# First attention: row maxima taken per score bank, two orders of work changed, one weight split moved into batch 0

### What is the reference?

```python
def _L0_xattn_ref(text, features, Wq, bq, Wk, bk):
    Q = jnp.einsum('btx,dx->btd', text, Wq) + bq
    K = jnp.einsum('bpx,dx->bpd', features, Wk) + bk
    scores = jnp.einsum('btd,bpd->btp', Q, K) * scale
    attn = jax.nn.softmax(scores, axis=-1)
    return jnp.einsum('btp,bpd->btd', attn, features)
...
    k = (hidden_states @ Wk).reshape(b, kv_len, N_KV_HEADS, HEAD_DIM)
    v = (hidden_states @ Wv).reshape(b, kv_len, N_KV_HEADS, HEAD_DIM)
...
x = x + _L0_xattn_ref(_layernorm(x, axis=-1), ctx_4096, ...)
x = x + _L0_ffn_ref(_layernorm(x, axis=-1), ...)
x = x + _L1_xattn_ref(_layernorm(x, axis=-1), ctx_4096, ...)
x = x + _L1_ffn_ref(_layernorm(x, axis=-1), ...)
```

### What was edited?

It does four things. The scores signal each bank, and the maxima of three of the four banks are taken as each comes, between other work. In ScalarE's and VectorE's programs a group of transposed probabilities now comes ahead of a weight piece, and the addition of the first query tile's result to x comes ahead of piece 12. In the preparation the context tiles are converted between the parts of the matrix m, and the split of Wk1 comes later. The split of Wv1 leaves the preparation and is done at the start of batch 0, with its own buffer and semaphores.

```diff
         @block.scalar                                  # in prepare
...
             act.wait_ge(s_id, 1)
-            context_hi(0)
+            context_hi(0, 1, 2, 3)
             for i in range(DC):
                 act.wait_ge(s_m, i + 1)
                 nc.scalar.activation(M["m"][:, 0, i, :], ps[:, i, :], ACT.Copy, scale=1.0 / SW).then_inc(s_mh, 1)
-            context_hi(1)
+                context_hi(4 + 2 * i, 5 + 2 * i)
+            context_hi(12)
             weight_hi(2)
-            context_hi(2)
-            context_hi(3)
-            weight_hi(3)
...
         @block.vector                                  # in prepare
             weight_lo(1)
-            context_lo(0)
+            context_lo(0, 1, 2, 3)
             for i in range(DC):
                 dve.wait_ge(s_mh, i + 1)
                 nc.vector.scalar_tensor_tensor(M["m"][:, 1, i, :], ps[:, i, :], 1.0 / SW, M["m"][:, 0, i, :],
                                                ALU.mult, ALU.subtract).then_inc(s_ml, 1)
-            context_lo(1)
+                context_lo(4 + 2 * i, 5 + 2 * i)
+            context_lo(12)
             dve.wait_ge(s_xin, 16)
             layer_norm_stats(nc, dve, Chain(dve, s_ch), K, M["stats"], s_var, s_pow, range(NT))
             weight_lo(2)
-            context_lo(2)
-            context_lo(3)
             normalised_tokens(nc, K, M, 0)
...
-            weight_lo(3)
...
         # attention0, ScalarE, one batch
                 for g in range(NG):
+                    probs_hi(b, 0, (g,))
                     weights_hi(b, 4 + g)
-                    probs_hi(b, 0, (g,))
...
                 for g in range(NG):
+                    probs_hi(b, 1, (g,))
                     weights_hi(b, 8 + g)
-                    probs_hi(b, 1, (g,))
...
+            act.wait_ge(M["wv_loaded"], 16)
+            nc.scalar.activation(K["wv"][:, 0], M["wv_raw"][:, :, :], ACT.Copy, scale=SW).then_inc(wv_hi, 1)
             with act.Fori(0, NB - 1) as b:
...
         # attention0, VectorE
+            def maximum(b, q, j):
+                dve.wait_ge(s_ready, 4 * (b * QT + q) + j + 1)
+                return nc.vector.reduce_max(mx[:, q, j:j + 1], ps[:, j, 0:CUT0[j][1]], AX.X)
+
             def bias(b, q, h, chain):
-                dve.wait_ge(s_ready, b * QT + q + 1)
-                for j, (o, w) in enumerate(CUT0):
-                    last = nc.vector.reduce_max(mx[:, q, j:j + 1], ps[:, j, 0:w], AX.X)
-                chain(last)
+                chain(maximum(b, q, 3))
                 keys_lo(b, h, (0,))
...
+                maximum(b, 0, 0)
                 weights_lo(b, 2)
+                maximum(b, 0, 1)
                 weights_lo(b, 3)
+                maximum(b, 0, 2)
                 bias(b, 0, 2, chain)
                 keys_lo(b, 2, (1, 2, 3))
                 magnitudes(b, 0)
                 for g in range(NG):
+                    if g < NG - 1:
+                        maximum(b, 1, g)
+                    probs_lo(b, 0, (g,))
                     weights_lo(b, 4 + g)
-                    probs_lo(b, 0, (g,))
                 row_sum(b, 0, chain)
                 bias(b, 1, 3, chain)
                 keys_lo(b, 3, (1, 2, 3))
                 for g in range(NG):
+                    probs_lo(b, 1, (g,))
                     weights_lo(b, 8 + g)
-                    probs_lo(b, 1, (g,))
+                attended(b, 0)
+                weights_lo(b, 12)
                 magnitudes(b, 1)
-                weights_lo(b, 12)
                 weights_lo(b, 13)
-                attended(b, 0)
                 row_sum(b, 1, chain)
...
+            dve.wait_ge(wv_hi, 1)
+            lo(K["wv"][:, 1].rearrange("p c n -> p (c n)"), M["wv_raw"][:, :, :].rearrange("p c n -> p (c n)"), SW,
+               K["wv"][:, 0].rearrange("p c n -> p (c n)"), wv_lo)
...
         # attention0, TensorE: scores, and ahead of the first value tile
-                if j == 3:
                     last.then_inc(s_ready, 1)
...
                 attend(b, 1, range(KT0), out)
+                pe.wait_ge(wv_lo, 1)
```

More of the change, by code:

```diff
@@ L136, in build @@
                 "turned": [a.enter_context(nc.semaphore(f"ctx_turned{j}")) for j in range(len(CUT0))],
+                "wv_raw": a.enter_context(nc.sbuf_tensor("wv_raw", [128, DC, 512], fp32)),
+                "wv_loaded": a.enter_context(nc.semaphore("wv_loaded")),
                 "xln": a.enter_context(nc.sbuf_tensor("xln0", [128, QT, D], fp32)),
@@ L208, in sem @@
             return c.enter_context(nc.semaphore(name))
-        raw = sb("w_raw", [128, 4, DC, 512], fp32)
+        raw = sb("w_raw", [128, 3, DC, 512], fp32)
         spl = sb("w_spl", [128, 2, 2, DC, 512], fp16)
@@ L213, in prepare @@
         wb32 = sb("wb32", [128, DC], fp32)
-        s_w = [sem(f"p_w{i}") for i in range(4)]
+        s_w = [sem(f"p_w{i}") for i in range(3)]
         s_var, s_pow, s_ch = sem("p_var"), sem("p_pow"), sem("p_ch")
@@ L218, in prepare @@
         block = c.enter_context(nc.Block())
-        weights = (Wq0, Wk0, Wk1, Wv1)
+        weights = (Wq0, Wk0, Wk1)
         @block.sync
@@ L249, in weight_hi, with context_hi @@
             def weight_hi(i):
-                dst = (spl[:, 0, 0], spl[:, 1, 0], K["wk"][:, 0], K["wv"][:, 0])[i]
+                dst = (spl[:, 0, 0], spl[:, 1, 0], K["wk"][:, 0])[i]
                 act.wait_ge(s_w[i], 16)
                 nc.scalar.activation(dst, raw[:, i], ACT.Copy, scale=SW).then_inc(s_hi, 1)
-            def context_hi(cut):
-                act.wait_ge(M["loaded"][cut], 16)
-                for kt in CUT_TILES[cut]:
+            def context_hi(*tiles):
+                for kt in tiles:
+                    if kt % 4 == 0:
+                        act.wait_ge(M["loaded"][kt // 4], 16)
                     natural_hi(nc, M, kt)
@@ L261, in _ @@
             act.dma_start(K["x"][:, :, :], x.rearrange("b (q p) d -> p (b q) d", p=128)).then_inc(s_xin, 16)
-            for i in (2, 3):
-                act.dma_start(raw[:, i], weights[i].rearrange("(c p) n -> p c n", p=128)).then_inc(s_w[i], 16)
+            act.dma_start(raw[:, 2], weights[2].rearrange("(c p) n -> p c n", p=128)).then_inc(s_w[2], 16)
+            act.dma_start(M["wv_raw"][:, :, :], Wv1.rearrange("(c p) n -> p c n", p=128)).then_inc(M["wv_loaded"], 16)
             act.wait_ge(s_id, 1)
-            context_hi(0)
+            context_hi(0, 1, 2, 3)
             for i in range(DC):
@@ L279, in weight_lo @@
                 hi, lo = ((spl[:, 0, 0], spl[:, 0, 1]), (spl[:, 1, 0], spl[:, 1, 1]),
-                          (K["wk"][:, 0], K["wk"][:, 1]), (K["wv"][:, 0], K["wv"][:, 1]))[i]
+                          (K["wk"][:, 0], K["wk"][:, 1]))[i]
                 dve.wait_ge(s_hi, i + 1)
@@ L284, in weight_lo, with context_lo @@
                                                ALU.mult, ALU.subtract).then_inc(s_lo, 1)
-            def context_lo(cut):
-                for kt in CUT_TILES[cut]:
+            def context_lo(*tiles):
+                for kt in tiles:
                     dve.wait_ge(M["nat_hi"], kt + 1)
@@ L393, in attention0 @@
         k_stored, v_stored = [sem(f"k_stored{i}") for i in range(2)], sem("v_stored")
+        wv_hi, wv_lo = sem("wv_hi"), sem("wv_lo")
         w_hi, w_lo, padded = sem("w_hi"), sem("w_lo"), sem("padded")
```

### What did one profiled run look like?

One profiled execution on the slowest core, in us unless ns is written; L12 is line 12 of the kernel. 1 busy time (PEld: TensorE's weight loads), 2 busy tenths in 40 slices (PEclk: granted clock), 3 DMA queues, 4 the chain that ended last, 5 costly groups with the idle time before them and its releaser, 6 DMA issues. The chain is left out here.

```text
span 2444.8 us, 41379 instructions
## 1 busy us (share of the span) xinstructions
PE 2258.7 (92%) x15248; PEld 1462.6 (60%) x15248; DVE 1777.0 (73%) x2743; ACT 1367.7 (56%) x2091; POOL 10.5 (0%) x20
## 2 busy tenths in 40 slices
PE   6999999975859999999899999999999989999978
PEld 3444444433337676776667676676666657667655
DVE  4454545448758887888788888788878878888866
ACT  3333333314446666666566666566666666666641
POOL 0000000000000000000000000000000000000000
PEclk8999999996979999999999999999999999999999
DMA  7566666542058999999999999999999998999981
GB/s 227 184 163 220 172 226 172 175 162 106 0 152 167 182 162 174 165 190 201 176 189 150 184 166 199 201 159 189 170 161 181 193 200 166 176 179 164 161 140 37
DMA packets 1133315, 411.96 MB, mean 169 GB/s; under 512 B 1074258, under 2 KB 1076306, under 8 KB 1132626
## 3 DMA queue, kind: packets, MB, share of 16 engines
q1 hardware_dynamic: 1111554, 371.77, 76.3%
q10 hardware_dynamic: 21584, 37.76, 4.6%
HBM read 98.52 MB, written 45.63 MB: 59 GB/s over the span
## 5 line engine op out<-in xcount | busy, mean ns | idle before, releaser
L1329 ACT ACTIVATE weights<-ps,row_max 128x1024 f32<-128x1024 f32 (+1 forms) x512 | 525.0, 1030 | 425.7 <-DVE row_max L1400 425.6
L1398 DVE TENSOR_REDUCE row_max<-ps 128x1 f32<-128x1024 f32 (+1 forms) x512 | 552.2, 1119 | 220.6 <-PE ps L59 208.2
L1379 DVE SCALAR_TENSOR_TENSOR weights<-weights,row_sum 128x1857 f16<-128x1857 f32 x256 | 549.9, 2148 | 27.1 <-ACT weights L1335 27.1
L1335 ACT ACTIVATE weights<-weights,row_sum 128x1857 f16<-128x1857 f32 x256 | 472.9, 1847 | 125.9 <-DMA weightsT<-weights 79.4
L57 PE MATMUL ps<-weightsT,values 128*128 128x256 f16 (+1 forms) x1920 | 523.6, 273 | 1.5 <-issue 1.5
L58 PE MATMUL ps<-weightsT,values 128*128 128x256 f16 (+1 forms) x1920 | 523.2, 272 | 0.3 <-issue 0.3
L59 PE MATMUL ps<-weightsT,values 128*128 128x256 f16 (+1 forms) x1920 | 523.3, 273 | 0.0
L57 PE MATMUL ps<-keys,qT 128*128 128x512 f16 (+1 forms) x1024 | 373.3, 365 | 35.7 <-ACT weights L1329 27.4
L58 PE MATMUL ps<-keys,qT 128*128 128x512 f16 (+1 forms) x1024 | 372.3, 364 | 0.0
L59 PE MATMUL ps<-keys,qT 128*128 128x512 f16 (+1 forms) x1024 | 371.8, 363 | 0.0
L57 PEld LDWEIGHTS ps<-weightsT,values 128*128 128x128 f16 (+1 forms) x1920 | 187.6, 98 | 28.2 <-issue 2.8
(11 more groups left out here) (271 smaller groups left out, 3173.9 us busy)
## 6 DMA issues: line engine op xcount, KB each, us to landing
values<-v_scr SPq DMA_DIRECT2D x16, 832.0 KB, 5.9
k_scr<-k_stage SPq DMA_DIRECT2D x16, 801.0 KB, 6.2
keys<-k_scr SPq DMA_DIRECT2D x16, 801.0 KB, 6.3
ctx_raw<-in_ctx_dram SPq DMA_DIRECT2D x12, 1024.0 KB, 10.4
v_scr<-v_stage SPq DMA_DIRECT2D x48, 256.0 KB, 2.9
wp_raw<-in_L_xattn_Wq_dram ACTq DMA_DIRECT2D x32, 256.0 KB, 5.0
wq_scr<-wp_spl ACTq DMA_DIRECT2D x32, 256.0 KB, 4.2
wp_raw<-in_L_xattn_Wo_dram ACTq DMA_DIRECT2D x32, 256.0 KB, 2.8
```

The source lines that it names most:

```text
L1329: nc.scalar.activation(sc[:, q, o:o + w], scores_half(f), ACT.Exp, bias=mx[:, q, 2:3], scale=1.0 / (SQ * SX), accum_out=rs[:, q, f:f + 1]) ...
L1335: nc.scalar.activation(hl[:, q, 0, 0:NK], sc[:, q, :], ACT.Copy, scale=rs[:, q, 3:4]).then_inc(h_done, 1)
L1379: nc.vector.scalar_tensor_tensor(dst, src, scale, hi, ALU.mult, ALU.subtract).then_inc(done, 1)
L1398: last = nc.vector.reduce_max(mx[:, q, f:f + 1], scores_half(f), AX.X)
```

### How fast was the old version?

| | |
|---|---|
| median of 3 runs | 2447.75 us (2447.05 to 2449.46) |
| profiled execution | 2446.61 us |
| its span | 2444.8 us |
| TensorE busy | 2258.7 us (92%) |
| VectorE busy | 1777.0 us (73%) |
| ScalarE busy | 1367.7 us (56%) |

### What happened to the run time?

About level: a run takes 0.49% more time than it did.

The changed kernel took 2460.6 us, median of 5 runs (2455.08 to 2461.74), beside 2447.05 us for the kernel before, measured with it: ratio 1.0049, 95% interval 1.0035 to 1.0064, some 13 us slower. It lies above the predicted range.

What follows compares the result with a forecast made beforehand. TensorE was taken to set the first attention's pace, losing time only to late PSUM banks. Terms -4.5 - 1 + 6 - 3.5 = -3 us gave 2445 us, range 2437 to 2457.

Steps and rivals of the forecast that it cites:

- slower case: Batch's end: longer wait for piece 15 brings following matmuls to low clock, some 3 us per batch, about 2457 us; slower: 0.27.
- the sum of -3 us: Whole kernel: first tile -4.5, second tile -1, batch's end +6, preparation -3.5 us, giving about 2445 us.
- early maxima: First attention, both bias chains: first tile gains about 1.1 us per batch; second gains 1.9 us, less about 1.6 us delay.
- tail: Batch's end: one more piece behind the last transposed group, 1 to 2 us more waiting per batch, 4 to 8 us in all.
- the start: Preparation: value weights' split leaves and context tiles fill VectorE's gaps, 3.5 us shorter, 2.3 us sure.
- shift of the pieces by one place: Pieces behind their transposed groups: piece 4 some 2 us later, carried to piece 7; about 1.6 us delay in second tile.

### Why was the prediction wrong?

**The main cause.** Putting each transposed group ahead of its weight piece made the kernel 22 us slower when it was done alone (2467.24 against 2445.27 us), and undoing it in the changed kernel gave 2433.64 us, 11.6 us faster than the same 2445.27 us. ScalarE works through its program in order. In the old order it converted a piece that was already loaded while it waited for TensorE's first transposed group of a tile; in the new one it waited 4.06 us with that piece at hand and took it afterwards. Every later piece of the tile moved back by one place, and five instead of four were left behind the last group. The piece at the end of each chain came late, and with it what TensorE needed next: the key banks behind piece 7, the bank of the attended values behind piece 15. The Trainium skill, "PSUM — Partial Sum Buffer", section "Engine vs sequencer instructions", calls the queues of ScalarE and VectorE strictly first in, first out; the 4.06 us agree.

Counted in the traces by the time at which VectorE converts the last value tile of the last batch (536.8 us before, 549.9 us after), the 13.1 us come together so, each row summed over the four batches (0.4 us lie elsewhere). The last column is the changed kernel with only the order of pieces and groups put back (524.0 us, 12.8 us less than before):

| step | predicted | measured | order put back |
|---|---|---|---|
| preparation, up to the first batch's scores | -3.5 us | -5.5 us | -6.1 us |
| first tile, up to the second tile's bias | -5.5 us | +0.1 us | -7.4 us |
| from there to the second addition to x | +6 us | +10.7 us | -2.3 us |
| from there to the second value tile's conversion, where the lower clock falls | only in the slower case | +7.4 us | +3.0 us |

So the sum of -3 us missed by 16 us: 7.4 us of lower clock that it held at nothing, 5.6 us of gain from the early maxima that did not come, 4.7 us of tail, less 2.0 us at the start. The prediction named the shift of the pieces by one place. It sized its delay of the second tile's bias nearly right (1.6 us per batch; 1.9 us lie between the changed kernel and the one with the order put back), but it took the maxima at some 12 us over four batches where they gave 7.4 us, the piece at the batch's end at 1 to 2 us where it cost 2.5 us, and the lower clock at nothing.

**The start was right in kind and too small.** The prediction counted 3.5 us, with 2.3 us sure, from the value weights' split leaving and from context tiles filling gaps. All tiles fitted: the context loads came in time, and 5.5 us were gained. The split in batch 0 cost nothing; it ended at 47.5 us, ahead of the first key tile at 48.9 us.

**The early maxima gave nothing in this order.** The prediction took 1.1 us per batch from the short waits on the key banks in the first tile, and 1.9 us per batch, less 1.6 us of delay by the later pieces, in the second: some 12 us of gain and 6.4 us of delay. The maxima's part is real: with both orders put back the wait on the key banks fell from 18.9 to 13.0 us, and the second bias, counted from the start of the batch's scores, came 7.4 us earlier over four batches. But the new order took these 7.4 us back in full. The 4.5 us of the first tile came in neither order: with both orders put back the first transposed group came 2.0 us earlier over four batches, and in the changed kernel 1.4 us (within 0.1 us of the old time in two batches, 0.6 to 0.7 us earlier in the others). In the first batch the later pieces then made the second bias 2.1 us later.

**The tail was mis-sized.** The prediction named it: one more piece behind the last group, and the addition of the second tile behind piece 15, 1 to 2 us per batch. The wait for that addition grew by 11.8 us over four batches (7.9 to 19.7 us), about 3 us each. The chain of pieces explains most of it: from the last transposed group to the addition the four batches took 54.4 us before and 64.5 us after, 2.5 us more per batch, and one piece costs 2.4 to 2.5 us there. With the order put back, and the clamp and the first tile's addition still moved, it was 54.0 us; so these two moves added nothing by themselves, and 1.4 us together with the new order (63.1 us with the clamp and the addition where they stood before). The last piece's load also met an 801 KB store of keys, which is issued once VectorE has clamped and summed the FFN rows, and took 6.1 us against a median of 3.1 us; but in the kernel before the load of piece 14 met it too (5.9 us). With the clamp moved ahead of the second tile's groups, out of the way of these loads, the kernel took 2446.71 us, 0.8 us above the kernel before instead of 13.6 us: that removed a cost both kernels had.

**The slower case came true.** The prediction gave 2457 us if the longer wait brought the matmuls behind it to the low clock, at some 3 us per batch. After waits of 4.5 to 5.8 us the second value tile took 4.2 to 5.3 us from the first, where it had taken 2.7 to 2.8 us: 7.4 us in all, 1.9 us per batch. It stood as the strongest way to end on the other side; with the tail at its measured size all four batches had it. Even 2457 us was too low, as the gain from the maxima stood in that sum.

**What stays open.** With the second tile's addition to x moved ahead of the low half of piece 15 the median was 2447.37 us, but the profiled execution took 2459.17 us and showed a new wait of 13.8 us for the first value tile's bank. Whether the addition or ScalarE's chain weighs more in a typical execution was not settled. Whether ScalarE's or VectorE's order alone would have cost the same was not tried.

### What carries over to other kernels?

In a program that runs in order, independent work with its input at hand belongs ahead of the instruction that will wait, and not behind it: moving the waited-for work first freed nothing, as it could not start earlier, and pushed every later piece back by one place. Where such pieces form a chain of loads through two buffers, price one more piece by the time from piece to piece in that chain, and look at what stands behind the last one. A late load beside it is a cost of the change only if the kernel before did not have it. When a waiting time on TensorE is forecast to grow, price the low clock behind it into the likeliest case.

### What was not expected of the hardware?

The low clock set in behind waits that hardly differ. In the kernel with the order put back the second value tile ran at it after waits of 2.69 and 2.13 us, with first matmuls of 0.61 us, and at the full clock after 2.33 and 2.05 us, with 0.39 us. The granted clock in the 3 to 4 us from these matmuls on was 0.66 and 0.58 in the first two cases and 1.00 in the others. So the length of the wait alone does not tell which of the two follows.
